# Attention over 64 tokens: keys or queries projected for four tiles at once behind both score halves

## Chip, cores, metric

The kernel runs on all 8 cores of one Trainium2 chip. Each core computes an eighth of the batch. The metric is the device time in microseconds of the slowest core, as the median of several runs.

## What is computed

For 512 sequences of 64 tokens with 128 features: eight heads of width 32, softmax attention in float32, a residual projection, and a relu.

```python
Q = jnp.einsum('bnd,hdk->bhnk', x, W_Q)
K = jnp.einsum('bnd,hdk->bhnk', x, W_K)
V = jnp.einsum('bnd,hdk->bhnk', x, W_V)
scores = jnp.einsum('bhnk,bhmk->bhnm', Q, K) * SCALE
attn = jax.nn.softmax(scores, axis=-1)
ctx = jnp.einsum('bhnm,bhmk->bhnk', attn, V)
ctx = ctx.transpose(0, 2, 1, 3).reshape(x.shape[0], x.shape[1], H * ATT)
return jax.nn.relu(ctx + x @ W_res)
```

## The kernel before

A core holds 4096 tokens: 32 tiles of 128 tokens (two sequences each), worked on as 16 pairs of tiles, numbered 0 to 15 (`LAST`). Each engine runs a program of its own, written out by hand; semaphores join them. A pair q passes these stations:

- **x in two parts.** x is split into a rounded high part (`round_x`: ScalarE for pairs 0 to 3, VectorE for the others) and a rest (`rest_x`, GpSimd), the weights likewise; a projection is the sum of three TensorE products (`three_products`).
- **Keys and queries** (`project_keys`, `project_queries`): six products of 256 columns each, into the two PSUM banks `kq_banks` (pair 1: `vr_banks`); ScalarE copies them to `kT` and `qT`.
- **Scores** in two halves (`first_scores`, `second_scores`). A half is 16 small float32 products, which the chip runs as 32 products with 32 weight loads. The second half waits on `half_scored`, that is until the first has finished. The first waits until VectorE has shifted the scores of the pair before.
- **Maximum, shift, turn.** VectorE takes the row maxima, subtracts them and turns 32 x 32 blocks (`turn_blocks`). ScalarE takes the exponential. Then 16 DMAs of 64 KB move the blocks of two pairs to other partitions: `SP_BLOCKS` from SyncE's queue, `POOL_BLOCKS` from GpSimd's. For the last two pairs TensorE turns the scores instead (`transpose`).
- **Values and residual** (`project_vr`): six products of 512 columns into `vr_banks`; ScalarE copies them to `v_blocks` (a ring of 4) and `res_sb` (a ring of `R_RING`).
- **Attend**: 32 float32 products of 32 queries each (64 products and 64 weight loads on the chip); for pairs in `WIDE` it is 16 of 64 queries (32 on the chip). Into `ctx_banks`; pair 13 and pair 15 use `kq_banks` and `score_banks`.
- **Finish.** VectorE divides by the sums (`context`), GpSimd adds the residual, ScalarE takes the relu, SyncE stores. The last pair goes tile by tile: VectorE adds, ScalarE takes the relu (`finish_last`) and issues the last store.

TensorE's order is the function `step`. Step s computes the scores of pair s; from step 5 (`LAG`) on it first attends to pair s - 5. Steps 1 to 4 have no attend. In step 0 filler products (`keep_busy`) stand in for work. Step 15 holds attends 10 and 11, step 16 attends 12 to 15.

An attend waits for the values, for the moves (even pairs), and for the scaling of the pair before. Each wait stands in the order of its engine's program: what follows it on that engine waits too.

## Time and profile before

| | before |
|---|---|
| runs | 107.7, 107.78, 108.53 us; median 107.78 |
| profiled execution | 108.61 us; span of its slowest core (core 2) 106.8 us |
| spans of the cores | 104.7 to 106.8 us |
| granted TensorE clock, mean | 0.980 to 0.993 of full speed |
| busy: TensorE, VectorE, ScalarE, GpSimd | 91%, 72%, 72%, 55% |

The span runs from the first to the last instruction of a core; the execution has 1.8 us more around it. The timelines and the chain are those of core 2 unless a core is named. Both give starts in microseconds from the span's start. The chain counts a product from the end of the one before, the timeline from its own start, so the two differ by up to 0.15 us at a place. A row `PE` is a TensorE product, `PEld` its weight load. "Idle before" names what ended the idle time as the profile infers it from semaphores. "q8 instruction" is the queue that brings TensorE's program into the engine.

### The profile page before, as it was taken

How to read it: one execution, taken by the hardware profiler on the slowest of the kernel's cores; microseconds unless marked ns; L12 is line 12 of the kernel's file. 1: busy time of each engine (PE TensorE's matmuls, PEld its weight loads, DVE VectorE, ACT ScalarE, POOL GpSimd, SP SyncE). 2: the span in 40 equal slices, each digit the busy share in tenths (PEclk: the TensorE clock that was granted, in tenths of full speed). 3: DMA queues.
4: the chain of work that ended last, by engine and by line, in shares of the span. 5: the costliest groups of instructions: out<-in, count | busy, mean ns of one | idle time of the engine just before them, and what ended most of it. 6: DMA issues, size and time to landing. Idle time of an engine off the chain costs nothing.

```text
span 106.8 us, 5257 instructions; the slowest of 8 cores (104.7 to 106.8 us)
## 1 busy us (share of the span) xinstructions
PE 96.7 (91%) x2338; PEld 78.5 (73%) x2338; DVE 76.9 (72%) x101; ACT 76.9 (72%) x150; POOL 58.3 (55%) x92
## 2 busy tenths in 40 slices
PE   5998999999999999999999999999999999994600
PEld 2576787977978787878888888887878887783500
DVE  1622998989895979797979797988888752933730
ACT  4103566988988696979697979797979775795240
POOL 7006977392299079706971597339530953417410
PEclk9999999999999999999999999999999999999975
DMA  2869910065244406527462656373635663445624
GB/s 68 233 113 165 351 58 6 0 174 176 49 124 152 110 22 150 174 68 216 124 180 52 206 147 194 78 217 92 187 88 155 157 184 86 135 142 183 209 98 109
DMA packets 10167, 14.50 MB, mean 136 GB/s; under 512 B 2112, under 2 KB 6720, under 8 KB 10016
## 3 DMA queue, kind: packets, MB, share of 16 engines
q1 hardware_dynamic: 8512, 11.15, 37.4%
q0 software_dynamic: 1344, 2.76, 9.6%
q8 instruction: 18, 0.29, 1.4%
q10 hardware_dynamic: 288, 0.26, 1.0%
q14 instruction: 5, 0.04, 0.2%
HBM read 2.62 MB, written 4.19 MB: 64 GB/s over the span
## 4 chain that ended last, share of the span: by engine, by line
PE 89%; DVE 2%; ACT 2%; issue 1%; POOLq 1%
PE kq_banks L294 26%; PE vr_banks L294 21%; PE score_banks L331 19%; PE ctx_banks L397 14%; PE ctx_banks L405 6%; DVE context_sb L609 1%; POOLq L52 1%; PE kq_banks L397 1%; PE score_banks L374 1%; PE kq_banks L374 1%; ACT out_sb L505 1%; ACT out_sb L510 1%; ACT qT L460 1%; DVE inv_sum L603 1%; DVE zeros L653 0%
## 5 line engine op out<-in xcount | busy, mean ns | idle before, releaser
L477 ACT ACTIVATE v_blocks<-vr_banks 64x256 f32<-64x256 f32 x60 | 23.1, 385 | 10.6 <-PE vr_banks L294 9.6
L574 DVE TENSOR_REDUCE row_max<-score_banks 128x16 f32<-128x1024 f32 x16 | 19.6, 1224 | 12.2 <-PE score_banks L331 11.0
L261 POOL TENSOR_TENSOR out_sb<-res_sb,context_sb 128x512 f32<-128x512 f32 x15 | 19.2, 1282 | 15.1 <-DVE context_sb L609 14.4
L244 POOL TENSOR_TENSOR x_lo<-x_in,x_hi 128x256 fp32r<-128x256 f32 x15 | 11.0, 738 | 23.8 <-DVE x_hi L637 17.7
L331 PE MATMUL score_banks<-kT,qT 32*64 32x64 f32 x1024 | 22.2, 223 | 0.7 <-ACT qT L460 0.2
L177 POOL DMA_DIRECT2D probs_t<-probs x42 | 21.0, 506 | 3.3 <-ACT probs L490 3.3
L331 PEld LDWEIGHTS score_banks<-kT,qT 32*64 32x64 f32 x1024 | 17.8, 132 | 5.9 <-ACT qT L460 2.0
L294 PE MATMUL kq_banks<-x_hi,w_lo 128*128 128x256 f32 x60 | 20.4, 341 | 0.0
L397 PEld LDWEIGHTS ctx_banks<-v_blocks,probs_t 128*32 128x32 f32 (+1 forms) x864 | 13.7, 111 | 6.5 <-issue 6.5
L598 DVE STREAM_TRANSPOSE turned<-shifted 128x1024 f32<-128x1024 f32 x14 | 17.4, 1245 | 0.5
L397 PE MATMUL ctx_banks<-v_blocks,probs_t 128*32 128x66 f32 (+1 forms) x864 | 16.1, 222 | 1.8 <-DVE context_sb L609 1.6
L583 DVE TENSOR_TENSOR shifted<-score_banks,row_max 128x1024 f32<-128x1024 f32 x14 | 17.1, 1224 | 0.5
L294 PE MATMUL kq_banks<-x_lo,w_hi 128*128 128x256 f32 x60 | 17.2, 286 | 0.0
L294 PE MATMUL kq_banks<-x_hi,w_hi 128*128 128x256 f32 x60 | 17.1, 286 | 0.0
L490 ACT ACTIVATE probs<-turned 128x1024 f32<-128x1024 f32 x14 | 14.7, 1050 | 0.8 <-DVE turned L598 0.8
L294 PEld LDWEIGHTS kq_banks<-x_hi,w_lo 128*128 128x128 f32 x60 | 11.7, 195 | 2.2 <-DVE w_lo L559 0.3
L460 ACT ACTIVATE qT<-kq_banks 128x512 f32<-128x512 f32 x15 | 9.0, 598 | 4.4 <-PE kq_banks L294 4.3
L294 PE MATMUL vr_banks<-w_lo,x_hi 128*128 128x512 f32 x30 | 12.0, 399 | 0.0
L294 PEld LDWEIGHTS kq_banks<-x_lo,w_hi 128*128 128x128 f32 x60 | 11.7, 195 | 0.2
L294 PE MATMUL vr_banks<-w_hi,x_lo 128*128 128x512 f32 x30 | 11.8, 394 | 0.0
L505 ACT ACTIVATE out_sb<-out_sb 128x512 f32<-128x512 f32 x15 | 9.3, 628 | 3.5 <-POOL out_sb L261 3.5
L294 PE MATMUL vr_banks<-w_hi,x_hi 128*128 128x512 f32 x30 | 11.7, 389 | 0.0
(61 smaller groups left out, 113.1 us busy)
## 6 DMA issues: line engine op xcount, KB each, us to landing
probs_t<-probs SPq DMA_DIRECT2D x70, 64.0 KB, 2.5
probs_t<-probs POOLq DMA_DIRECT2D x42, 64.0 KB, 2.2
out<-out_sb SPq DMA_DIRECT2D x5, 512.0 KB, 4.1
out<-out_sb SPq DMA_DIRECT2D x5, 256.0 KB, 3.0
x_in<-x_t SPq DMA_DIRECT2D x1, 1024.0 KB, 12.4
x_in<-x_t SPq DMA_DIRECT2D x1, 512.0 KB, 9.0
w_in<-w_t SPq DMA_DIRECT2D x2, 128.0 KB, 2.8
x_in<-x_t SPq DMA_DIRECT2D x1, 256.0 KB, 3.4
```

Source lines behind the costliest of these rows:

```text
L177: eng.dma_start(probs_t[g % P_RING][to:to + BLOCK, n, :, :, :].rearrange("p u hp k -> p (u hp k)"), probs[g % 2][BLOCK * n:BLOCK * n + BLO ...
L244: nc.gpsimd.tensor_tensor(x_lo[:, c], x_in[:, c], x_hi[:, c].bitcast(fp32), ALU.subtract).then_inc(x_split, 1)
L261: nc.gpsimd.tensor_tensor(out_sb[i][:, u, :], res_sb[q % R_RING][:, :, :], context_sb[q % C_RING][:, :, :], ALU.add).then_inc(added, 1)
L294: last = nc.tensor.matmul(psum, stationary, moving, start=(n == 0), stop=(n == 2))
L331: last = nc.tensor.matmul(score[j][N * b:N * b + N, u, 2 * c + i, :], qT[q % 2][rows, c, tok], kT[q % 2][rows, c, tok], start=True, stop=True)
L397: last = nc.tensor.matmul(ctx_of(q)[to, u].rearrange("p (j hp) e -> p j hp e", j=2)[:, :, hp, :], stationary, v_blocks[q % V_RING][:, u, n ...
L477: last = nc.scalar.activation(v_blocks[q % V_RING][64 * j:64 * j + 64, :, b, :, j, 0:ATT], v[:, :, j, :, :], ACT.Copy)
L490: nc.scalar.activation(probs[q // 2 % 2][:, :, u, :].rearrange("p c u k -> p c (u k)"), turned[q % 2][:, :, :], ACT.Exp, scale=SCALE).then ...
L505: nc.scalar.activation(o, o, ACT.Relu).then_inc(finished, 1)
L574: nc.vector.tensor_reduce(out=row_max[q % 2][:, :], in_=score_banks[:, :].rearrange("p (h k) -> p h k", k=N), axis=AX.X, op=ALU.max).then_ ...
L583: last = nc.vector.tensor_tensor(shifted[q % 2][:, :].rearrange("p (kh h k) -> p h kh k", kh=2, h=2 * H), score_banks[:, :].rearrange("p ( ...
L598: nc.vector.transpose(turned[q % 2][:, :, :].rearrange("p c q -> p (c q)"), shifted[q % 2][:, :]).then_inc(turns_made, 1)
```

## The change

- `project_group_keys` and `project_group_queries` project four tiles (two pairs, a group) at once: six products of 512 columns into all of `kq_banks`. From step 0 to step 13 every step holds one such group, keys in even steps and queries in odd ones, behind both score halves, which now always stand side by side. Pairs 0 and 1 are projected as before. ScalarE copies a group with one instruction of 1024 elements. `qT` and `kT` hold four tiles each.
- x is split one step earlier (`s + 5` for `s + 4`); `rest_x(3)` stands ahead of the splitting of the value weights.
- Step 0 ends with the keys of group 1; its second run of three filler products is gone.
- Values 14 move from step 15 to step 14, and values 15 from behind the last score half to between attend(10) and attend(11). The first score half of step 15 stands ahead of attend(10).
- Pair 15 is summed by 64 queries (`WIDE`).
- The residual ring has 5 buffers; the wait for GpSimd's sum in `copy_vr` goes by it.
- Moves: 8 from SyncE and 8 from GpSimd (before 10 and 6). All stores but the last pair's are 256 KB.
- The last pair's two relus run on VectorE.

The diff, cut to its core:

```diff
-    WIDE = {LAST - 1}
-    SINGLE_STORES = range(LAST - 5, LAST)
-    V_RING, R_RING, C_RING, P_RING, O_RING = 4, 4, 4, 3, 3
-    SP_BLOCKS, POOL_BLOCKS = range(10), range(10, QB * QB)
+    WIDE = {LAST - 1, LAST}
+    V_RING, R_RING, C_RING, P_RING, O_RING = 4, 5, 4, 3, 3
+    SP_BLOCKS, POOL_BLOCKS = range(8), range(8, QB * QB)
...
+        group_psum = kq_banks[:, :].rearrange("p (c n) -> p c n", c=CHUNKS)
...
                 for q in CTX_PAIRS.get(s, []):
-                    if q in SINGLE_STORES:
+                    if q < LAST:
                         store(2 * q, 2, finished, q + 1)
-                    elif q % 2 == 1 and q < LAST:
-                        store(2 * q - 2, GT, finished, q + 1)
...
-                if s + 4 < PAIRS:
-                    rest_x(s + 4)
+                if s == 0:
+                    rest_x(4)
+                if s + 5 < PAIRS:
+                    rest_x(s + 5)
...
+            def project_group_keys(g):
+                pe.wait_ge(x_split, 2 * g + 1)
+                if g == 1:
+
+                    pe.wait_ge(first_keys_copied, 1)
+                    pe.wait_ge(queries_copied, 1)
+                else:
+                    pe.wait_ge(queries_copied, query_copies(2 * g - 1))
+                for c in range(CHUNKS):
+                    last = three_products(group_psum[:, c, :], slice(c * 128, c * 128 + 128), group_columns(g), False)
+                last.then_inc(keys_projected, 1)
+
+            def project_group_queries(g):
+                pe.wait_ge(group_keys_copied, g)
+                for c in range(CHUNKS):
+                    last = three_products(group_psum[:, c, :], slice(F + c * 128, F + c * 128 + 128),
+                                          group_columns(g), False)
+                last.then_inc(queries_projected, 1)
...
-                if s < LAG:
-
+                if s < LAST:
+                    if s >= LAG:
+                        attend(s - LAG)
                     first_scores(s)
                     second_scores(s)
                     if s == 0:
                         keep_busy(3)
-                    project_keys(s + 1)
-                    project_queries(s + 1)
-                    if s == 0:
-                        keep_busy(3)
-                    else:
+                        project_keys(1)
+                        project_queries(1)
+                    if s < LAST - 1:
+                        project_group(s)
+                    if s > 0:
                         project_vr(s - 1)
-                elif s < LAST:
-                    attend(s - LAG)
+                    if s == LAST - 1:
+                        project_vr(s)
+                elif s == LAST:
                     first_scores(s)
-                    project_keys(s + 1)
-                    second_scores(s)
-                    project_queries(s + 1)
-                    project_vr(s - 1)
-                elif s == LAST:
                     attend(LAST - 5)
-                    first_scores(s)
-                    project_vr(LAST - 1)
+                    project_vr(LAST)
                     attend(LAST - 4)
                     second_scores(s)
-                    project_vr(LAST)
                     transpose(LAST - 1)
...
+            def copy_group_keys(g):
+                act.wait_ge(keys_projected, g + 2)
+
+                if g >= 2:
+                    act.wait_ge(scored, 2 * g - 2)
+                nc.scalar.activation(kT[g % 2][:, :, :], group_psum, ACT.Copy).then_inc(group_keys_copied, 1)
...
                 if q >= V_RING:
                     act.wait_ge(attended, 2 * (q - V_RING) + 2)
+                if q >= R_RING:
                     act.wait_ge(added, q - R_RING + 1)
...
-            for u in range(2):
-                finish_last(u)
             act.wait_ge(last_finished, 2)
...
+            def finish_last(u):
+                o = out_sb[LAST // 2 % O_RING][:, 2 + u, :]
+                dve.wait_ge(last_added, u + 1)
+                nc.vector.tensor_scalar(o, o, 0.0, None, ALU.max).then_inc(last_finished, 1)
```

Two places of TensorE's program show what moves. The first is one step of the running stretch (an attend, the scores, and what follows up to the next change of work). Before:

```order
L397 MATMUL ctx_banks<-v_blocks,probs_t 32x2x33 x32
L331 MATMUL score_banks<-kT,qT 64x64 x16
L294 MATMUL kq_banks<-x_hi,w_lo 128x256
L294 MATMUL kq_banks<-x_lo,w_hi 128x256
L294 MATMUL kq_banks<-x_hi,w_hi 128x256
L294 MATMUL kq_banks<-x_hi,w_lo 128x256
L294 MATMUL kq_banks<-x_lo,w_hi 128x256
L294 MATMUL kq_banks<-x_hi,w_hi 128x256
L331 MATMUL score_banks<-kT,qT 64x64 x16
```

Behind these rows stand six more like the `kq_banks` rows (the queries) and the six of the values. After, the same place:

```order
L426 MATMUL ctx_banks<-v_blocks,probs_t 32x2x33 x32
L360 MATMUL score_banks<-kT,qT 64x64 x32
L304 MATMUL kq_banks<-x_hi,w_lo 128x512
L304 MATMUL kq_banks<-x_lo,w_hi 128x512
L304 MATMUL kq_banks<-x_hi,w_hi 128x512
L304 MATMUL kq_banks<-x_hi,w_lo 128x512
L304 MATMUL kq_banks<-x_lo,w_hi 128x512
L304 MATMUL kq_banks<-x_hi,w_hi 128x512
```

The two score halves have moved together, and twelve products of 256 columns have become six of 512.

The second place is step 15 and the first half of step 16, from attend(11) on (`v_blocks3`) to attend(13) (`v_blocks1`). Before:

```order
L397 MATMUL ctx_banks<-v_blocks3,probs_t2 32x2x33 x32
L331 MATMUL score_banks<-kT1,qT1 64x64 x16
L294 MATMUL vr_banks<-w_lo,x_hi 128x512
L294 MATMUL vr_banks<-w_hi,x_lo 128x512
L294 MATMUL vr_banks<-w_hi,x_hi 128x512
L294 MATMUL vr_banks<-w_lo,x_hi 128x512
L294 MATMUL vr_banks<-w_hi,x_lo 128x512
L294 MATMUL vr_banks<-w_hi,x_hi 128x512
L374 MATMUL kq_banks<-identity,shifted0 128x128 x8
L397 MATMUL ctx_banks<-v_blocks0,probs_t0 32x2x33 x32
L374 MATMUL score_banks<-identity,shifted1 128x128 x8
L397 MATMUL kq_banks<-v_blocks1,probs_t0 32x2x33 x32
```

After, from attend(11) to the program's end:

```order
L426 MATMUL ctx_banks<-v_blocks3,probs_t2 32x2x33 x32
L360 MATMUL score_banks<-kT1,qT1 64x64 x16
L403 MATMUL kq_banks<-identity,shifted0 128x128 x8
L426 MATMUL ctx_banks<-v_blocks0,probs_t0 32x2x33 x32
L403 MATMUL score_banks<-identity,shifted1 128x128 x8
L426 MATMUL kq_banks<-v_blocks1,probs_t0 32x2x33 x32
L426 MATMUL ctx_banks<-v_blocks2,probs_t1 64x2x33 x16
L426 MATMUL score_banks<-v_blocks3,probs_t1 64x2x33 x16
L52 UNCONDITIONAL_BRANCH
```

The values of pair 15 no longer stand between the last score half and the transpose of pair 14, and the program ends with two attends of 16 rows in place of one of 16 and one of 32.

## Rows read from the trace of the kernel before

**Rows 1.** The page: busy time and instructions by engine; the chain's shares.

```profile
PE 96.7 (91%) x2338; PEld 78.5 (73%) x2338; DVE 76.9 (72%) x101; ACT 76.9 (72%) x150; POOL 58.3 (55%) x92
...
PE 89%; DVE 2%; ACT 2%; issue 1%; POOLq 1%
```

**Rows 2.** Chain in order of time, step 13: start us, length us, piece.

```profile
74.59 1.07 PE ctx_banks L397 x64
75.66 0.62 PE score_banks L331 x32
76.28 0.91 PE kq_banks L294 x6
...
78.72 1.38 PE vr_banks L294 x6
```

**Rows 3.** The same chain: steps 0, 1 and 2, values of pair 14.

```profile
12.13 0.67 PE ctx_banks L405 x3
...
12.81 0.74 PE score_banks L331 x32
...
17.30 0.67 PE score_banks L331 x32
...
18.70 1.62 PE kq_banks L294 x12
...
87.29 1.59 PE kq_banks L294 x6
```

**Rows 4.** TensorE's timeline, tail: start us, length us, operation, idle before.

```profile
89.88 0.69 PE L331 MATMUL score_banks<-kT,qT 32*64 32x64 f32 x32
...
93.28 1.27 PE L397 MATMUL ctx_banks<-v_blocks,probs_t 128*32 128x66 f32 x64 [0.25 <-issue]
94.49 1.09 PE L374 MATMUL score_banks<-identity,shifted 128*128 128x128 f32 x8
95.51 1.14 PE L397 MATMUL kq_banks<-v_blocks,probs_t 128*32 128x66 f32 x64
98.24 1.16 PE L397 MATMUL ctx_banks<-v_blocks,probs_t 128*64 128x66 f32 x32 [1.59 <-DVE context_sb L609]
99.33 1.14 PE L397 MATMUL score_banks<-v_blocks,probs_t 128*32 128x66 f32 x64
```

**Rows 5.** The page, queue of instruction blocks: packets, MB, share.

```profile
q8 instruction: 18, 0.29, 1.4%
```

**Rows 6.** DMA queues, 95.0 to 95.2 us: instruction blocks.

```profile
q8 instruction: 1, 0.02, 51.9%
```

**Rows 7.** DMA queues, 73.9 to 74.1 us: instruction blocks.

```profile
q8 instruction: 1, 0.02, 50.0%
```

**Rows 8.** TensorE's timeline on core 5, attend(12) and attend(14).

```profile
92.89 1.14 PE L397 MATMUL ctx_banks<-v_blocks,probs_t 128*32 128x66 f32 x64
...
97.22 1.16 PE L397 MATMUL ctx_banks<-v_blocks,probs_t 128*64 128x66 f32 x32 [0.84 <-ACT probs_t L496]
```

**Rows 9.** VectorE's timeline, tail: shift of pair 15, last sum.

```profile
92.17 1.23 DVE L589 TENSOR_TENSOR shifted<-score_banks,row_max 128x1024 f32<-128x1024 f32 x1
...
102.06 0.42 DVE L632 TENSOR_TENSOR out_sb<-vr_banks,context_sb 128x256 f32<-128x256 f32 x1
```

**Rows 10.** ScalarE's timeline, tail: the last two relus.

```profile
102.39 0.70 ACT L510 ACTIVATE out_sb<-out_sb 128x256 f32<-128x256 f32 x2
```

**Rows 11.** Groups by line: busy us, mean ns of one, idle.

```profile
L460 ACT ACTIVATE qT<-kq_banks 128x512 f32<-128x512 f32 x15 | 9.0, 598 | 4.4 <-PE kq_banks L294 4.3
...
L637 DVE CAST x_hi<-x_in 128x256 fp32r<-128x256 f32 x12 | 3.4, 282 | 0.0
```

**Rows 12.** Line 177, moves: ns min/median/max, first and last start us.

```profile
L177 SPq DMA_DIRECT2D probs_t<-probs x70: 507/592/2070, 20.5 to 91.2; - x70
L177 POOL DMA_DIRECT2D probs_t<-probs x42: 498/498/679, 20.8 to 86.3; - x42
...
DMA to landing us min/median/max: 1.9/2.4/4.0
```

More of the change, by code:

```diff
@@ L67, in build_attention_program @@
         x_lo = sb("x_lo", [128, TOKENS], fp32r)
-        qT = [sb(f"qT{i}", [128, CHUNKS, PAIR]) for i in range(2)]
-        kT = [sb(f"kT{i}", [128, CHUNKS, PAIR]) for i in range(2)]
+        qT = [sb(f"qT{i}", [128, CHUNKS, 2 * PAIR]) for i in range(2)]
+        kT = [sb(f"kT{i}", [128, CHUNKS, 2 * PAIR]) for i in range(2)]
         row_max = [sb(f"row_max{i}", [128, 2 * H]) for i in range(2)]
@@ L142, in query_psum, with group_columns, query_copies @@
             return (vr_banks if q == 1 else kq_banks)[:, 512:1024].rearrange("p (c n) -> p c n", c=CHUNKS)
+        group_psum = kq_banks[:, :].rearrange("p (c n) -> p c n", c=CHUNKS)
+        def group_columns(g):
+            return slice(2 * g * PAIR, 2 * (g + 1) * PAIR)
+        def query_copies(q):
+            return q + 1 if q < 2 else q // 2 + 2
         def vr_psum(q):
@@ L211, in _ @@
             for i in range(O_RING):
-                stores = sum(3 if g == groups - 1 else 2 if 2 * g in SINGLE_STORES else 1
-                             for g in range(i, groups, O_RING))
+                stores = 2 * len(range(i, groups, O_RING)) + (1 if (groups - 1) % O_RING == i else 0)
                 sp.wait_ge(stored[i], 16 * stores)
@@ L277, in _ @@
             rest_x(2)
+            rest_x(3)
             split_vr_weights()
@@ L320, in project_queries, with project_group @@
                 last.then_inc(queries_projected, 1)
+            def project_group_keys(g):
[14 more added lines that the diff above has]
+                last.then_inc(queries_projected, 1)
+            def project_group(s):
+                if s % 2 == 0:
+                    project_group_keys(s // 2 + 1)
+                else:
+                    project_group_queries(s // 2 + 1)
             def score_rows(q, i):
@@ L526, in step @@
                         finish(q)
-                if 1 <= s < LAST:
-                    copy_keys(s + 1)
-                    copy_queries(s + 1)
+                if s % 2 == 0 and 2 <= s < LAST - 1:
+                    copy_group_keys(s // 2 + 1)
+                elif s % 2 == 1 and s < LAST - 1:
+                    copy_group_queries(s // 2 + 1)
             a, b = X_LOADS[0]
@@ L536, in _ @@
             round_x(2)
+            round_x(3)
             copy_keys(1)
             copy_queries(1)
-            round_x(3)
+            copy_group_keys(1)
             for s in range(PAIRS):
@@ L569, in copy_first_keys @@
                 dve.wait_ge(keys_projected, 1)
-                nc.vector.tensor_copy(kT[0][:, :, :], key_psum(0)).then_inc(first_keys_copied, 1)
+                nc.vector.tensor_copy(kT[0][:, :, columns(0)], key_psum(0)).then_inc(first_keys_copied, 1)
             def maxima(q):
@@ L649, in step @@
                     turn_blocks(s)
-                if s + 4 < PAIRS:
-                    round_x(s + 4)
+                if s == 0:
+                    round_x(4)
+                if s + 5 < PAIRS:
+                    round_x(s + 5)
             nc.vector.memset(zeros[:, :], 0.0).then_inc(zeros_set, 1)
```

35 lines of the change are left out of this document (14 added, 21 removed).

## The prediction

> **What bounds the kernel now.** I read the chain of waits first. TensorE holds 89% of it, and its own work fills the span [rows 1]. The other engines hold next to nothing of the chain. So I price the change in TensorE's time, stage by stage, and ask of the others only whether they deliver before TensorE wants it.
>
> The chain splits into four stretches. From step 5 on every step takes 5.51 us: attend 1.07, half the scores 0.62, keys 0.91, the other half 0.62, queries 0.91, values and residual 1.38, one behind the other with nothing between, as step 13 shows [rows 2]. Steps 1 to 4 have no attend. There both score halves stand side by side and take 1.40 (17.30 to 18.70), not 1.24, because the second half must wait for the first to finish; the twelve key and query products behind them take 1.62, and with values the step is 4.4 [rows 3]. Step 0 ends in three filler products, and step 1 starts at 12.81 [rows 3]. Last comes the tail, from step 15 (attend(10) at 85.5 to 85.6, that is 74.59 plus two steps) to the end at 106.8.
>
> The tail holds the one large gap. attend(13) starts at 95.51 and attend(14) only at 98.24, though an attend takes 1.07: 1.6 us of nothing [rows 4]. What attend(14) waits for by the code (pair 14's exponentials, its values, pair 12's scaling) was all there before. The instruction queue explains it. It loads TensorE's program in 18 blocks of together 0.29 MB, 16 KB each [rows 5]; 2338 products with as many weight loads [rows 1] make some 260 instructions a block. One such load begins in the 0.2 us from 95.0 [rows 6], just ahead of the gap. I take the gap as the wait for that block. Its boundary then lies ahead of attend(14). The boundary before it is 256 instructions back: attend(13) is 128, the transpose of pair 15 is 16, waits are 3, so it falls 17 instructions into attend(12), which starts at 93.28 [rows 4]. On entering one block the next is asked for, and 98.24 - 93.28 = 4.96 us later it can run. On core 5 the same two rows are 4.33 us apart [rows 8]. I use 5.0, with 4.3 to 5.1 as bounds. In a running step the load comes ahead of time. The load asked for at the boundary 13 instructions into attend(8), which starts at 74.59 [rows 2], begins at 73.9 to 74.1 already [rows 7]. In the tail a load began 1.7 us behind its boundary (93.28 to 95.0), so this one was asked for at about 72.3, when the twelve query and value products (24 instructions, 2.3 us) were still to run. The sequencer reads ahead, by 24 + 13 = 37 instructions at least, where no wait bars it.
>
> **The change, part by part.**
>
> *Keys or queries of four tiles.* Instead of six products of 256 columns after each score half there are six of 512 after both halves. The before kernel has this shape once: values of pair 14, six products of 512 behind scores, 1.59 [rows 3]. A step becomes 1.07 + 1.40 + 1.59 + 1.38 = 5.44, say 5.45, against 5.51, so -0.06: the two switches saved are nearly paid back by the wait between the halves. Steps 5 to 13: -0.54. Steps 1 to 4: 1.62 becomes 1.59, together -0.12. Step 0 now ends in the first group of keys, 1.39 behind other projections (as the values do [rows 2]), from 12.13 to 13.52, in place of filler: +0.71 against 12.81 [rows 3]. Step 14 projects values 13 and 14 and no keys: 5.45, -0.06. Sum: +0.71 - 0.12 - 0.54 - 0.06 = 0.0; step 15 starts when it did.
>
> *Who must deliver.* ScalarE's copy of 1024 elements lies between one copy of 512, 0.6, and two [rows 11]; I take 1.05, nearer the upper end. With copy of values, exponential and relu ahead of it, it ends about 5.1 us into a step, and the next scores start at 6.5. In steps 1 and 3 the cover is 0.2 us; if it is gone the price is what is missing, twice. VectorE has its score at 2.5 us into the step and ends the shift at 5.0, again against 6.5. GpSimd issues two more moves per two steps, 2 x 0.498 = 1.0 us, and SyncE two fewer of 0.59 and up [rows 12]. GpSimd is busy 55% [rows 1], so 1.0 in 10.9 fits. What queues behind its moves is one x rest, wanted a step and a half later; if that cover were gone, keys would wait 1.0 every other step, 5 in all. All of this I cost at 0. The stores of 256 KB add one issue per two pairs to SyncE, which has just been relieved of two: 0.
>
> *Step 15.* Before: attend(10), a score half, values 14, attend(11), and the second half at 89.88. After: half, attend(10), values 15, attend(11): 0.62 + 1.07 + 1.5 + 1.07, the second half again at about 89.85. But values 15 no longer follow it, and the fifth residual buffer lets ScalarE copy values 14 as soon as attend(10) is done.
>
> *Block boundaries in the tail.* They sit at fixed counts from the program's start. After has 119 products fewer (84 projections, 3 fillers, 32 in pair 15), 238 instructions, and 7 waits fewer: 245. Of the old count from the gap's boundary to the end, 197, nothing is left, so that boundary is gone. The one before it moves to 208 ahead of the end, 53 instructions into attend(13); the next to the 25th of the 64 of the second score half; the next to the 38th of attend(10). I take a lead of 64, between the 37 shown and the 104 back to the wait ahead of step 15's scores. The sequencer then enters that last block 0.4 us into step 15, at 85.9, so the next can run at 90.9. It is wanted at 89.85 + 0.25 = 90.1. Forecast: a stop of 0.8 there (bounds: 0 if it leads by 104 and a load takes 4.3; 1.5 if it reads nothing ahead). The following block is asked for at 90.9 and comes at 95.9.
>
> *The tail.* The second half ends at 91.3. VectorE needs 2.5 from there, maximum and shift at 1.23 each: 93.85. Before, attend(11)'s scaling stood ahead of them and the shift ended at 92.17 + 1.23 = 93.40 [rows 9]. Before, the transpose of pair 15 started at 94.49 only, because attend(12) stood ahead of it and had to wait for the last moves: SyncE issued its tenth at 91.2 and landing takes 1.9 at least [rows 12], so 93.28. Now SyncE's eighth is out some 1.3 us earlier and GpSimd's at 86.3 + 1.0; with the longest landing, 4.0, that one is there at 91.3. attend(12) runs at about 92.2, and the transpose at 93.9. attend(13) follows 1.02 later, at 94.9, meets its boundary at 95.35 and stops 0.55. attend(14) 96.5, attend(15) 97.6, against 99.33: -1.73.
>
> *Pair 15 by 64 queries.* Pair 14 is summed like that now: 32 products from 98.24 to 99.33, 1.09, against 1.07 for 64 narrow ones [rows 2, 4]. Halving the count saves no time in itself: 0. Its worth is the 64 instructions counted above.
>
> *Last relus on VectorE.* Before, the last sum ended at 102.06 + 0.42 = 102.48 and ScalarE's relus at 103.09 [rows 9, 10], queued behind pair 14's relu. After, two relus of 256 elements stand in VectorE's own chain, between 0.28 (a cast of that size [rows 11]) and 0.42 (the sum of that size [rows 9]): 0.3 each. The last sum lies 102.48 - 99.33 = 3.15 behind the start of attend(15): 97.6 + 3.15 + 0.6 = 101.35, against 103.09. So -1.74; from there to the end nothing changes (3.7 us).
>
> **Sum.** Stages up to step 15 0.0, tail -1.75. The profiled execution took 108.61 (span 106.8); the runs have their median at 107.78. I take the difference as it is: 107.78 - 1.75 = 106.0.
>
> **Rivals.** (1) No stop at all: the sequencer is far enough ahead, or loads take 4.3. Then the shift ends at 93.2 to 93.4, attend(13) starts at 94.5, attend(15) at 96.6, and 2.7 are saved: 105.0. For it: core 5's 4.33. Against: 4.96 on core 2, the slowest, which sets the time.
> (2) The gap before attend(14) is not the block, and stays. Then the tail of rival 1 with 1.6 added: 106.6. For it: the rows put the gap down to a wait on VectorE's scaling. The Trainium skill, "Runtime: NRT & Kernel Launch", section Instruction fetch mechanics, says the program is streamed in 16 KiB blocks and that crossing a boundary is mostly hidden. By that rule this rival holds; the block size agrees with the trace (0.29 MB in 18), the hiding does not at this one place (1.6 us).
> (3) Slower: block loads bind in the dense part. attend and both score halves are now 256 instructions within 2.5 us, before they were spread over 3.2. If the sequencer did not read ahead, the block entered 8 instructions into an attend of the steady stretch would be left 3.4 us later, 1.6 before its successor comes, the next one 4.3 later (0.7), and the two tail stops would grow by 0.6: 106.0 + 2.9 = 108.9. It decides from a lead under some 10 instructions or a load of over 6.5 us. Against: the load that came ahead [rows 7], and before passed 256 instructions in 3.2 us at 74.6 with no gap.
>
> **How the numbers follow.** Forecast 0.47 (own range 105.4 to 106.8), rival 1 0.25 (104.6 to 105.4), rival 2 0.12 (106.2 to 107.0), rival 3 0.08; 0.08 is for a delivery that I costed at 0 and that misses (107 to 108). Range: 104.6 leaves out little of rival 1, 107.2 leaves out rival 3 and the misses. One per cent, what a measurement of this kernel can tell from none, is 106.7. Below it lie 0.42 of the forecast, rival 1 and 0.05 of rival 2: 0.72. Within it the forecast's upper edge, the rest of rival 2, the misses and 0.02 of rival 3: 0.22. Slower by over 1% is the rest of rival 3: 0.06.
>
> **What would show it.** Steps of 5.45 from step 5 on with 1.40 from first to last score; step 1 at 13.5; 17 blocks loaded; a stop of about 0.8 inside the second score half of step 15 and one of 0.5 inside attend(13); no gap ahead of attend(14); 32 products of pair 15 in 1.09. Gaps inside attends or scores of steps 5 to 13 would mean rival 3; a gap ahead of attend(14) rival 2. The prediction falls if ScalarE's copy makes scores wait in every step, or if GpSimd's moves land late for an attend.

## Result and profile after

The changed kernel takes 107.13 us (median; 106.68 to 108.67), the kernel before 107.81 in the runs beside it: a ratio of 0.992 with a 95% interval of 0.990 to 0.995, so 0.8 us saved (0.6 to 1.1). Forecast were 106.0 and 1.8 saved. The direction and the range held, the size did not. On another chip the same pair gave 0.989 (0.985 to 0.992), 107.7 against 109.0.

Every ratio leaves out runs that took over 1.5% more than the fastest of the same kernel or had one die at a lower clock: so the first profiled execution of the changed kernel, where core 0's clock fell in the tail, and six of the twelve runs called "later loads wait" below, whose median with them, 108.61, is that of the kernel before (108.60). Most rows below are from a second profile of the changed kernel: 107.78 us, span of the slowest core (core 2) 106.0.

The page of that profile: busy time, block loads, shares of the chain [rows 1, 5].

```profile
PE 94.0 (89%) x2218; PEld 73.2 (69%) x2219; DVE 79.9 (75%) x103; ACT 75.7 (71%) x134; POOL 65.1 (61%) x106
...
q8 instruction: 17, 0.28, 1.5%
...
PE 70%; POOL 8%; DMA 7%; DVE 5%; issue 4%; SPq 1%; ACT 0%
```

TensorE has 119 weight loads fewer and as many products fewer (the record of one product is missing), and 17 blocks in place of 18. But it holds 70% of the chain, not 89%: GpSimd and a DMA have entered it. The chain in order of time (start us, length us, piece) shows where. First its beginning, up to the keys of group 2 [rows 3]:

```profile
2.19 7.37 DMA x_in<-x_t
...
10.08 1.44 POOL x_lo L252 x2
...
12.15 1.29 POOL w_lo L259
13.45 1.07 POOL v_blocks L236
...
17.65 1.39 POOL x_lo L252 x2
...
19.08 1.65 PE kq_banks L304 x6
```

The tokens of pairs 2 and 3 took 7.37 us to land, GpSimd splits them, then the value weights, clears buffers and splits pairs 4 and 5, and TensorE waits for these in step 2. Now step 13 of the same chain [rows 2]:

```profile
74.79 1.07 PE ctx_banks L426 x64
75.86 0.67 PE score_banks L360 x32
...
76.57 0.69 PE score_banks L360 x32
77.26 1.58 PE kq_banks L304 x6
78.85 1.36 PE vr_banks L304 x6
80.21 1.07 PE ctx_banks L426 x64
```

From attend to attend it is 80.21 - 74.79 = 5.42, and 1.40 from the first score to the keys. TensorE's timeline in the tail of this core [rows 4]:

```profile
89.89 0.98 PE L360 MATMUL score_banks<-kT,qT 32*64 32x64 f32 x32
90.80 1.09 PE L403 MATMUL kq_banks<-identity,shifted 128*128 128x128 f32 x8
92.21 1.14 PE L426 MATMUL ctx_banks<-v_blocks,probs_t 128*32 128x66 f32 x64 [0.32 <-issue]
93.45 1.09 PE L403 MATMUL score_banks<-identity,shifted 128*128 128x128 f32 x8
94.48 0.65 PE L426 MATMUL kq_banks<-v_blocks,probs_t 128*32 128x66 f32 x26
96.64 0.78 PE L426 MATMUL kq_banks<-v_blocks,probs_t 128*32 128x66 f32 x38 [1.50 <-issue]
97.35 1.16 PE L426 MATMUL ctx_banks<-v_blocks,probs_t 128*64 128x66 f32 x32
98.34 1.11 PE L426 MATMUL score_banks<-v_blocks,probs_t 128*64 128x66 f32 x32
```

The gap ahead of attend(14) is gone, and attend(13) stops after 26 products, that is ahead of its 53rd instruction. VectorE's timeline in the same stretch, scalings of pairs 13 and 14 and the last two relus [rows 9]:

```profile
97.76 0.69 DVE L638 TENSOR_TENSOR context_sb<-kq_banks,inv_sum 128x512 f32<-128x512 f32 x1
...
98.85 0.69 DVE L638 TENSOR_TENSOR context_sb<-ctx_banks,inv_sum 128x512 f32<-128x512 f32 x1
...
100.61 0.56 DVE L667 TENSOR_SCALAR out_sb<-out_sb 128x256 f32<-128x256 f32 x1
...
102.23 0.29 DVE L667 TENSOR_SCALAR out_sb<-out_sb 128x256 f32<-128x256 f32 x1
```

GpSimd's timeline, the sums of pairs 13 and 14:

```profile
98.53 2.49 POOL L269 TENSOR_TENSOR out_sb<-res_sb,context_sb 128x512 f32<-128x512 f32 x2 [2.72 <-DVE context_sb L638]
```

ScalarE's timeline, the relu of pair 14 [rows 10]:

```profile
101.05 0.63 ACT L539 ACTIVATE out_sb<-out_sb 128x512 f32<-128x512 f32 x1 [0.59 <-POOL out_sb L269]
```

GpSimd adds pairs 13 and 14 back to back; ScalarE's relu of pair 14 follows at 101.05, its store at 101.70. VectorE has hardly a pause from 97.46 to the end of its last relu at 102.52.

By stage, as a mean over the cores of two profiles each (before: the first and one more, below; after: without core 0 of the first). An attend's last product is taken at its start, a store at its issue:

| stage, us | before | after | difference | predicted |
|---|---|---|---|---|
| to the first score product | 8.23 | 8.07 | -0.16 | 0 |
| from there to attend(0) | 22.15 | 22.71 | +0.56 | +0.59 |
| attend(0) to the start of step 15 | 55.18 | 54.33 | -0.85 | -0.60 |
| start of step 15 to attend(13)'s last product | 10.77 | 10.76 | -0.01 | -0.07 |
| from there to the store of pair 14 | 5.75 | 4.51 | -1.24 | -1.67 |
| from there to the end | 3.95 | 4.30 | +0.35 | with the line above |
| span | 106.03 | 104.68 | -1.35 | -1.75 |

### The profile page after: what moved, and what is told of

It reads as the page before. It is cut to its first block, busy times and chain, and to the rows that moved or that the text cites. A ratio compares the mean times of both kernels' runs of the same rounds, so it can differ in the third digit from the quotient of the medians.

```text
span 106.9 us, 4994 instructions; the slowest of 8 cores (102.9 to 106.9 us)
## 1 busy us (share of the span) xinstructions
PE 95.0 (89%) x2218; PEld 74.3 (70%) x2219; DVE 80.1 (75%) x103; ACT 75.7 (71%) x134; POOL 65.0 (61%) x106
## 4 chain that ended last, share of the span: by engine, by line
PE 76%; DVE 10%; ACT 6%; issue 4%
PE kq_banks L304 21%; PE score_banks L360 18%; PE vr_banks L304 17%; PE ctx_banks L426 12%; PE ctx_banks L434 4%; ACT v_blocks L511 4%; DVE shifted L612 2%; DVE row_max L603 2%; DVE x_hi L671 2%; PE kq_banks L426 2%; PE score_banks L403 1%; DVE turned L627 1%; ACT res_sb L515 1%; PE score_banks L426 1%; DVE context_sb L651 1%
## 5 line engine op out<-in xcount | busy, mean ns | idle before, releaser
L188 POOL DMA_DIRECT2D probs_t<-probs x56 | 27.8, 503 | 2.4 <-ACT probs L524 2.4
L252 POOL TENSOR_TENSOR x_lo<-x_in,x_hi 128x256 fp32r<-128x256 f32 x15 | 10.9, 733 | 16.3 <-DVE x_hi L671 9.3
L304 PE MATMUL kq_banks<-x_hi,w_lo 128*128 128x512 f32 (+1 forms) x32 | 14.2, 445 | 0.0
L304 PE MATMUL kq_banks<-x_lo,w_hi 128*128 128x512 f32 (+1 forms) x32 | 12.6, 393 | 0.0
L304 PE MATMUL kq_banks<-x_hi,w_hi 128*128 128x512 f32 (+1 forms) x32 | 12.4, 387 | 0.0
L304 PE MATMUL vr_banks<-w_hi,x_lo 128*128 128x512 f32 x30 | 11.7, 390 | 0.0
L304 PE MATMUL vr_banks<-w_hi,x_hi 128*128 128x512 f32 x30 | 11.7, 389 | 0.0
L638 DVE TENSOR_TENSOR context_sb<-ctx_banks,inv_sum 128x512 f32<-128x512 f32 x14 | 9.7, 691 | 0.5
L493 ACT ACTIVATE qT<-kq_banks 128x1024 f32<-128x1024 f32 x7 | 7.2, 1027 | 3.6 <-PE kq_banks L304 3.6
L489 ACT ACTIVATE kT<-kq_banks 128x1024 f32<-128x1024 f32 x7 | 7.2, 1026 | 3.1 <-PE kq_banks L304 3.1
```

The lines of the kernel that those rows point to most:

```text
L188: eng.dma_start(probs_t[g % P_RING][to:to + BLOCK, n, :, :, :].rearrange("p u hp k -> p (u hp k)"), probs[g % 2][BLOCK * n:BLOCK * n + BLO ...
L252: nc.gpsimd.tensor_tensor(x_lo[:, c], x_in[:, c], x_hi[:, c].bitcast(fp32), ALU.subtract).then_inc(x_split, 1)
L304: last = nc.tensor.matmul(psum, stationary, moving, start=(n == 0), stop=(n == 2))
L638: nc.vector.tensor_tensor(context_sb[q % C_RING][:, :, :].rearrange("p u (h k) -> p u h k", h=H), ctx_of(q)[:, :, :, 0:ATT], inv_sum[q % 2 ...
```

## Experiments

Ratios are to the kernel before on the same chip. Of longer edits the main lines are shown, with `...` for the others.

| run | ratio | 95% interval |
|---|---|---|
| changed kernel again | 0.989 | 0.985 to 0.992 |
| buffers cleared early | 0.991 | 0.988 to 0.994 |
| pairs 2, 3 loaded first | 0.991 | 0.987 to 0.995 |
| later loads wait | 0.993 | 0.988 to 0.997 |
| pair 15 by 32 queries | 0.991 | 0.987 to 0.995 |
| fillers ahead of attend(15) | 0.989 | 0.985 to 0.993 |
| last relus on ScalarE | 0.991 | 0.988 to 0.995 |
| loads first, one relu on ScalarE | 0.986 | 0.982 to 0.991 |
| pair 14's sum on VectorE | 0.991 | 0.988 to 0.994 |
| that and later loads wait | 0.990 | 0.987 to 0.994 |
| before, blocks shifted | 1.006 | 1.003 to 1.010 |
| before again | 1.002 | 0.999 to 1.005 |

The intervals of all runs built on the changed kernel overlap; what they tell is in their traces.

### The two kernels again

No edit.

> The changed kernel itself, nothing edited, as the measure for the three runs beside it. Theory A (clearing the value buffers early, pair 15 by 32 queries and the relus on ScalarE changed nothing that ends last): it has their ratio to the kernel before, 0.990 to 0.992. Theory B (they gained or lost something): 0.985 or below, or 0.996 and above.

Theory A, just past its range: 0.989, and none of the edits that follow moved the time clear of it.

> The kernel before itself, nothing edited, for a second profile of it and the span of each core in every execution. Theory A (the gap ahead of attend(14) differs from core to core and from run to run, 1.0 to 1.9 us in the first profile, and the core that I read, the slowest, had one of the longest): the gaps lie between 1.0 and 2.0 again with a mean of about 1.4, on other cores than then; from the start of step 15 to the end the cores take 20.5 us in the mean and the slowest of the eight 0.5 to 0.9 more. Theory B (the gap is the same on each core in most executions, 1.7 to 1.9): mean 1.7 or more, 20.9 and above on most cores. The time itself is that of the kernel before, 0.997 to 1.003.

The gap ahead of attend(14) was 0.2 on core 1, 2.6 on core 2 and 1.1 to 1.7 on the others. TensorE's timeline in this second profile of the kernel before, attend(13) and attend(14) on core 1:

```profile
95.75 1.13 PE L397 MATMUL kq_banks<-v_blocks,probs_t 128*32 128x66 f32 x64 [0.19 <-ACT probs_t L496]
96.93 1.16 PE L397 MATMUL ctx_banks<-v_blocks,probs_t 128*64 128x66 f32 x32
```

The same on core 2:

```profile
94.85 1.14 PE L397 MATMUL kq_banks<-v_blocks,probs_t 128*32 128x66 f32 x64
98.45 1.16 PE L397 MATMUL ctx_banks<-v_blocks,probs_t 128*64 128x66 f32 x32 [2.47 <-issue]
```

Mean 1.44 (first profile 1.42, there 1.0 to 1.9), tail 20.46 in the mean (20.48). In the first profile core 2 had 1.76 and a tail of 21.26. So it is theory A for the gap, but not for the slowest core, core 0 this time, whose tail of 20.75 lies only 0.3 above the mean. What differs between equal programs is the block's arrival: it could run 3.4 to 5.6 us after the one before was entered.

### Is the gap a block?

```diff
-            keep_busy(8)
+            keep_busy(5)
+            for _ in range(29):
+                nc.tensor.matmul(ctx_banks[0:32, 0:64], zeros[:, 0:32], zeros[:, 0:64], start=True, stop=True)
             project_keys(0)
```

> The kernel before with one edit at its very start: three of the first eight filler products become 29 small ones (32 weight columns, 64 columns), so that every instruction behind them stands 52 places later in TensorE's program and every block boundary 52 instructions earlier in the work. Nothing else is changed, nothing is left out. Theory A (the gap ahead of attend(14) is the wait for an instruction block): the boundary at the 17th instruction of attend(12) moves ahead of the wait for the moves, into the second score half of step 15, which is entered at about 90.4 us; the next block can run 5 us later, at 95.4, and is wanted at about 96.2, inside attend(13). So the gap of 1.6 us ahead of attend(14) goes, with at most 0.3 at the new place, and the median falls by 1.2 to 1.7, from 107.8 to 106.1 to 106.6. A stop of up to 1.1 at the new place ahead of the second half, should the block ahead of it be late too, would leave 0.5 of that: 107.3. Theory B (the gap is a wait on another engine): it stays ahead of attend(14), 107.7 to 108.0.

Theory A in cause, neither in time. Nothing but 52 instructions at the very start was added, and the gap left its place: no stop ahead of attend(14), and one inside attend(13), behind the 38th product, where the boundary now lies. TensorE's timeline on core 3:

```profile
94.63 0.78 PE L397 MATMUL kq_banks<-v_blocks,probs_t 128*32 128x66 f32 x38
96.96 0.65 PE L397 MATMUL kq_banks<-v_blocks,probs_t 128*32 128x66 f32 x26 [1.55 <-issue]
```

So the gap is the wait for a block. But on six of eight cores the stop was 1.2 to 2.0, about as long as the gap was, and the kernel got 0.6% slower. The block was entered at 89.6 to 90.9, as planned, yet the load asked for there began 3.5 to 4.5 us later on these and one more core (1.0 to 2.0 at the tail's boundary in the kernel before) and its block ran 5.7 to 7.4 us after the entry, not 5. The last moves were on their way then. Whether they, or the wait for them ahead of attend(12), held the load was not tried; on these seven cores it began 0.9 to 1.9 us after attend(12) had started, in the kernel before 1.1 to 2.1, which fits the wait.

### What ends last

```diff
-    WIDE = {LAST - 1, LAST}
+    WIDE = {LAST - 1}
```

> The changed kernel with pair 15 summed by 32 queries again: 32 products more, so 64 instructions more on TensorE, all at the very end. Theory A (TensorE stops at the boundaries of its instruction blocks): a boundary 256 instructions behind the one in attend(13) now lies 16 instructions ahead of the end, inside attend(15) behind its 56th product. The block could be entered at about 95.2 us of the span, so the next comes at about 100.2, where it is wanted at 98: a stop of about 2 us in attend(15), 18 blocks loaded, and the median at 108.6 to 109.3. Theory B (the width counts for itself): no stop there, 107.0 to 107.3.

The stop came where theory A puts it, behind the 56th or 57th product. TensorE's timeline on core 1, attend(15):

```profile
97.87 1.06 PE L426 MATMUL score_banks<-v_blocks,probs_t 128*32 128x66 f32 x57
101.44 0.32 PE L426 MATMUL score_banks<-v_blocks,probs_t 128*32 128x66 f32 x7 [2.51 <-issue]
```

On the eight cores it was 1.1 to 2.7. But the kernel was not slower by 1.5 to 2.2 us: 0.991. The last relu ended 0.6 later in the mean, the end of the span 0.05 (table below). So the end of attend(15) is not what ends last. That was tested by a delay of known size:

```diff
+                if q == LAST:
+                    for _ in range(3):
+                        nc.tensor.matmul(score_banks[:, 0:512], zeros[:, 0:128], zeros[:, :], start=True, stop=True)
```

> The changed kernel with three filler products of 512 columns (0.7 us) at the head of attend(15), behind its waits. Theory A (from the end of attend(13) on VectorE's queue sets the end, not attend(15), which is done 0.5 us for its first tile and 1.6 us for its second before VectorE comes to it): the last relu ends at most 0.3 us later, counted from the end of attend(13), and the median rises by 0 to 0.3. Theory B (the step of the prediction: the end follows the start of attend(15) by a fixed 3.75 us and the stores): it rises by 0.6 to 0.8.

Theory A: the ratio is that of the changed kernel beside it (0.989). TensorE's timeline on core 7, the slowest:

```profile
99.06 0.82 PE L420 MATMUL score_banks<-zeros 128*128 128x512 bf16 x3
99.81 1.16 PE L429 MATMUL score_banks<-v_blocks,probs_t 128*64 128x66 f32 x32
```

VectorE's timeline there, the first instruction on attend(15)'s sums:

```profile
100.54 0.21 DVE L649 RECIPROCAL inv_sum<-score_banks 128x8 f32<-128x8 f32 x1 [0.39 <-PE score_banks L429]
```

Of the 0.75 us more on TensorE VectorE waited 0.39, and got 0.27 of that back, as its first relu no longer ran beside GpSimd's sum (0.29 here, 0.56 above). The last relu ended 0.2 later in the mean, the end did not move. The other direction, an earlier last relu, by giving both relus back to ScalarE, behind its others:

```diff
...
             for q in (LAST - 4, LAST - 3, LAST - 2, LAST - 1):
                 finish(q)
+            for u in range(2):
+                finish_last(u)
...
```

> The changed kernel with the last two relus back on ScalarE, behind its four others. Theory A (the move was neutral: VectorE's two relus add 0.8 to 0.9 us to its chain, but ScalarE is done with the relu of pair 14 only at about 100.3 us and would add its two behind that): 106.9 to 107.3, and ScalarE's second relu ends within 0.2 us of where VectorE's ends now, counted from the start of attend(15). Theory B (VectorE's relus are what the tail lost): they end 0.4 us earlier, 106.5 to 106.8.

It ended 0.25 earlier, and the end came as late as before: theory A in time. With the first relu alone on ScalarE, ahead of pair 14's, and the loads of the run "pairs 2, 3 loaded first" (next section):

```diff
...
+            finish_last_act(0)
             finish(LAST - 1)
...
```

> The kernel of the run ahead of this one (pairs 2 and 3 loaded first) and a second edit: the relu of the last tile but one runs on ScalarE, ahead of the relu of pair 14, where ScalarE is idle; that of the last tile stays on VectorE. Theory A (behind attend(13) VectorE's queue of 16 instructions ends last, with 0.57 us for the first of the two relus): the last relu ends 0.4 to 0.6 us earlier, counted from the end of attend(13), and the median falls by 0.2 to 0.5 more. Theory B (the last three stores, 512 KB, end last; they land by what went before them): the relu ends earlier, the last store lands as much later behind its issue, and the time is within 0.15 of the run ahead.

The last relu ended 0.6 earlier, the end came 0.03 earlier: theory B by the trace. The ratio, 0.986, is the lowest of all, but its interval holds that of the changed kernel. In numbers, means over eight cores (the kernel before 16, the changed kernel the 15 of the stage table), in us from attend(13)'s last product:

| run | store of pair 14 | last relu ends | GpSimd's DRAIN ends | end |
|---|---|---|---|---|
| kernel before | 5.75 | 6.34 | 8.58 | 9.70 |
| changed kernel | 4.51 | 5.34 | 8.48 | 8.81 |
| pair 15 by 32 queries | 4.53 | 5.94 | 8.49 | 8.86 |
| fillers ahead of attend(15) | 4.52 | 5.54 | 8.49 | 8.80 |
| last relus on ScalarE | 4.51 | 5.09 | 8.48 | 8.83 |
| one relu on ScalarE | 4.51 | 4.73 | 8.49 | 8.78 |
| pair 14's sum on VectorE | 3.84 | 5.67 | 7.26 | 8.31 |
| that and later loads wait | 3.84 | 5.67 | 7.26 | 8.62 |

DRAIN is the instruction that closes GpSimd's program; it is taken up below. In the first six rows the end goes with the store of pair 14, not with the last relu. The edit of the last two rows moves that store. It also gives both last relus to ScalarE, and GpSimd's last sum is now that of pair 13:

```diff
...
+            def add_pair_14():
+                q, g = LAST - 1, LAST // 2
+                dve.wait_ge(scaled, q + 1)
+                dve.wait_ge(stored[g % O_RING], g // O_RING * 32)
+                nc.vector.tensor_tensor(out_sb[g % O_RING][:, 0:2, :], res_sb[q % R_RING][:, :, :],
+                                        context_sb[q % C_RING][:, :, :], ALU.add).then_inc(last_added, 1)
...
```

> The changed kernel with one edit in the last stage: the residual of pair 14 is added on VectorE, behind its scaling, and not on GpSimd behind the sum of pair 13; the relus of the last two tiles run on ScalarE, which has room then. Theory A (the end follows the end of attend(13) through GpSimd's two sums, the relu of pair 14 and its store: in seven profiles with the changed tail 4.51 us from the last product of attend(13) to the issue of that store on nearly every core, and 4.2 to 4.5 from there to the end, whatever attend(14) and attend(15) do): the store is issued 3.6 to 3.8 us behind the last product of attend(13), the last store of all at about the time it is now, and the end comes 0.2 to 0.6 earlier, a ratio of 0.984 to 0.989. Theory B (VectorE's queue, now 0.7 longer ahead of the last tiles, ends last): the end moves by less than 0.1, or comes up to 0.4 later; 0.990 to 0.994.

VectorE's timeline on core 2, the moved sum, done at 99.75:

```profile
98.97 0.78 DVE L673 TENSOR_TENSOR out_sb<-res_sb,context_sb 128x512 f32<-128x512 f32 x1
```

ScalarE's timeline there: the relus of pairs 13 and 14 without a pause between them.

```profile
99.23 1.18 ACT L544 ACTIVATE out_sb<-out_sb 128x512 f32<-128x512 f32 x2 [2.64 <-POOL out_sb L271]
```

Store 0.67 earlier, last relu 0.33 later, end 0.5 earlier: by this trace theory A. The time, 0.991, does not show it: an interval of 0.3% to either side is as large as the gain. Nor does the last row bear it out, with the same tail and a store as early: on six of its eight cores the end came at 8.7 to 8.9, as in the changed kernel.

What ends last can be read from all these traces. On every core the span ends 0.45 us after the last store has landed or 0.23 us after GpSimd's DRAIN, whichever is later. Line 52 in the second profile of the changed kernel, core 4: duration in ns, start in us.

```profile
L52 POOLq DRAIN  x1: 6027/6027/6027, 99.3 to 99.3; - x1
```

GpSimd's timeline there, its last two sums:

```profile
98.22 2.49 POOL L269 TENSOR_TENSOR out_sb<-res_sb,context_sb 128x512 f32<-128x512 f32 x2 [1.72 <-DVE context_sb L638]
```

The last store landed at 104.59, DRAIN ended at 105.37, the span at 105.60. Line 52 in the first profile of the kernel before, core 4, where the last store landed at 104.21 and the span ended at 104.67:

```profile
L52 POOLq DRAIN  x1: 4806/4806/4806, 98.8 to 98.8; - x1
```

DRAIN ended 4.66 us behind GpSimd's last sum on every core of every kernel built on the change, and 3.52 behind it in the kernel before and in its shifted form. It ended last on 5 of the 15 cores of the changed kernel in the stage table and on none of the 16 before; by the landings alone the changed kernel would end 4.11 behind the store of pair 14, so about 0.2 of the 0.35 lost there is DRAIN. In the shifted program too the two last sums follow each other without a pause, so that is not why it takes longer. GpSimd issues 56 moves in place of 42; whether they are why was not tried.

### What the start costs

In the first profile VectorE's two casts of pairs 4 and 5 took 2.29 us beside GpSimd's clearing (a cast alone takes 0.28 [rows 11]). VectorE's timeline on core 0:

```profile
13.62 2.29 DVE L671 CAST x_hi<-x_in 128x256 fp32r<-128x256 f32 x2
```

GpSimd's timeline there:

```profile
13.71 2.05 POOL L236 MEMSET v_blocks<- 128x1056 f32 x2
```

The edit clears the last two buffers early:

```diff
             set_zeros(v_blocks[:2])
+            pool.wait_ge(w_split, 2)
+            set_zeros(v_blocks[2:])
             rest_x(1)
...
             split_vr_weights()
-            set_zeros(v_blocks[2:])
```

> The changed kernel with one edit: GpSimd clears the value buffers 2 and 3 right after VectorE has split the key and query weights (some 5.3 us), where it is idle, and not behind the value weights (11.8 to 15.8 us). Nothing is left out. Theory A (VectorE's two casts of x at the end of step 0 are held up by GpSimd's clearing beside them, and the late shift of pair 1 opens the gap of 0.9 us ahead of the scores of pair 2 on four of eight cores): the two casts take 0.25 us each in place of 1.33 to 2.29 together, the gap is below 0.3 on every core, from the first score product to attend(0) it is 22.3 to 22.6 us on all cores, and the median falls by 0.5 to 0.9, from 107.1 to 106.2 to 106.6. Theory B (the casts are long by themselves or wait for x): they stay above 1.3 together, the gap stays, 107.1. Theory C (the gap goes, but the tail alone sets the time): casts short, no gap, 106.9 to 107.2.

Half of A: the casts took 0.46 to 0.52 together on seven cores, so the clearing had held them (on core 2, 1.38 together, beside GpSimd's splitting of the value weights). The Trainium skill, "SBUF — State Buffer", section Who interferes with whom, says that VectorE and GpSimd share one pair of ports and that it is held exclusively; the 2.29 against 0.48 agree. But three cores still took 23.3 to 23.9 to attend(0), from another cause. TensorE's timeline on core 5, the first product of group 1's keys:

```profile
12.36 0.50 PE L305 MATMUL kq_banks<-x_hi,w_lo 128*128 128x512 f32 x1 [1.22 <-POOL x_lo L252]
```

ScalarE's timeline there, the rounding of pairs 2 and 3:

```profile
10.39 0.73 ACT L498 ACTIVATE x_hi<-x_in 128x256 fp32r<-128x256 f32 x2 [2.66 <-DMA x_in<-x_t]
```

VectorE's timeline there, the two casts:

```profile
12.71 0.49 DVE L672 CAST x_hi<-x_in 128x256 fp32r<-128x256 f32 x2
```

The first group of keys needs pairs 2 and 3 in step 0, and there their tokens landed at 10.37. In seven profiles with the loads as the change has them, 25 of 56 cores took 22.7 to 24.1 us to attend(0), the others 22.4. Two other ways to bring these tokens in. First from ScalarE's queue, while SyncE issues pair 1, waits for them and then issues the rest:

```diff
...
+            for i in (0, 2):
+                a, b = X_LOADS[i]
+                act.dma_start(x_in[:, a:b], x_t[:, a:b]).then_inc(x_loaded[i], 16)
```

> The changed kernel with one edit in its loads: the tokens of pairs 2 and 3 are loaded from ScalarE's queue, right behind those of pair 0, and SyncE issues the value weights and the tokens of pairs 4 to 15 only when they have landed. Nothing is left out. In the profiles so far these tokens landed between 5.7 and 10.9 us, and where it was 9.6 or later, it took 22.9 to 24.1 us from the first score product to attend(0), else 22.36. The kernel before took 22.0 to 22.5 whenever they landed. Theory A (the change put the first group of keys, which needs pairs 2 and 3, ahead of these tokens): they land by 8 us on every core, 22.3 to 22.5 us on all eight, no gap ahead of step 1 or 2, and the median falls by 0.3 to 0.7 against the changed kernel beside it. Theory B (the start is absorbed, the stops in the tail of other cores set the time): 22.4 on all cores as well, but the median within 0.2 of it. Theory C (the tokens land late for another reason than their place in the queue): some cores still above 22.9.

They landed by 6.7 on every core and the stretch was 22.35 to 22.6. But the first score product came at 8.74 in the mean (8.13): the query weights, now loaded beside 256 KB more, landed at 4.6 to 6.4 (3.9 to 5.5 in three profiles without the edit). That made 31.14 against 30.74 to attend(0), nothing gained. Second, by a wait alone:

```diff
                 if i == 2:
+                    sp.wait_ge(x_loaded[2], 16)
                     sp.dma_start(w_in[:, 2 * F:], w_t[:, 2 * F:]).then_inc(w_loaded[2], 16)
```

> The changed kernel with one wait more: SyncE issues the value weights and the tokens of pairs 4 to 15 only when those of pairs 2 and 3 have landed; nothing is loaded ahead of the key and query weights that was not before (loading pairs 2 and 3 from ScalarE's queue had brought them in by 6.9 us, but the first score product came 0.6 us later). Theory A (these tokens land late because of the 1.75 MB that the queue issues right behind them): they land by 8.5 us on every core, first score product at 8.1 us as before in the mean, from there to attend(0) 22.36 on all but one or two cores (22.8 in the mean of the profiles so far), and the median falls by 0.2 to 0.5, to a ratio of 0.985 to 0.989. Theory B (they land late because of what other cores load): still past 9.5 us on two to four cores, ratio 0.989 to 0.992.

The tokens landed by 7.2 on every core, the first score product came at 8.12, and still four cores needed 22.65 to 23.24: now the value weights landed at 10.8 to 11.7 there, GpSimd split them late, and its clearing fell on VectorE's casts again. No gain in time is shown. The chain of core 0, VectorE's two casts:

```profile
13.54 2.36 DVE x_hi L672 x2
```

> The two edits of the runs ahead of this one together (pair 14's sum on VectorE with the last relus on ScalarE; the later loads wait for pairs 2 and 3). Theory A (start and tail add up, being at the two ends of one chain on TensorE): the sum of the two gains, 0.4 to 1.0 us below the changed kernel, a ratio of 0.980 to 0.986. Theory B (the slowest core is set by its block stops and takes back what it gains): no more than the better of the two alone.

0.990, no better than the parts; one core took 25.1 to attend(0). This decides between A and B as little as the parts did: inconclusive.

## Where the prediction held and where it failed

**Steps: held.** 5.42 us where 5.45 was forecast. Rival 3, a stop at nearly every block, did not come; there were stops of 0.4 to 1.0 on none to three cores of a profile, most at one boundary near 56 us.

**Boundaries: held in place, rough in size.** 17 blocks; no gap ahead of attend(14), so rival 2 is out; a stop behind exactly 26 products of attend(13), where 53 instructions were counted; 0.57 in the mean of the first profile (seven cores), 0.9 in the second, 0.55 forecast. In the second score half 0.8 was forecast; it was 0.3 or less in the first profile and up to 0.7 in the second. Rival 1, no stop at all, held on single cores only. One count does not come out of its own terms: 256 - 128 - 16 - 3 leaves 109, which is 19 instructions into attend(12) and not 17; by the traces it is 17, as the ninth product comes late there on six of 16 cores, and nothing hung on the two.

**Pair 15 by 64 queries: held** (1.0 to 1.1 for 32 products), and the 64 instructions it saves would have put a boundary into attend(15); that stop did not show in the time.

**Deliveries "all at 0", and the +0.71 of step 0: the sum held by luck, its working did not.** On cores where the tokens of pairs 2 and 3 came in time the stretch to attend(0) grew by 0.2 to 0.4, on the others by 0.5 to 2.1. I had read core 2, where they had landed at 5.6. The prediction's list of who must deliver to step 0 has ScalarE's copy, VectorE's shift and GpSimd's moves, but not the load and not GpSimd's clearing beside VectorE's casts.

**"Last relus on VectorE", 2 x 0.3, and "from there to the end nothing changes": mis-sized.** 0.56 and 0.29, since the first runs beside GpSimd's sum, and VectorE, without the pauses that the gap had given it, comes to attend(15) late. From the start of attend(15) to the last relu it took 4.18 on core 2, not 3.75. It did not matter, since that chain does not end last: the landing of the last stores or GpSimd's DRAIN does. From the store of pair 14 on the end came 0.35 later than before, where nothing was to change: the last store is issued 0.85 behind that one and not 0.62, and DRAIN ends 4.66 behind GpSimd's last sum and not 3.52. GpSimd's two more moves, which "I cost at 0", may be behind the latter; that is not shown.

**The step that failed: "I take the difference as it is: 107.78 - 1.75".** The tail, -1.75 in the sum, measured -0.90. For the changed kernel the forecast had 19.55 us from step 15 to the end; it took 19.57 in the mean of the table's 15 cores. What was subtracted from was wrong. The 1.75 was read on core 2 in one profiled execution, with a tail of 21.26 us and a gap of 1.76. That execution (108.61) was 0.8 above the median to which I applied it, and the mean core had a tail of 20.48 and a gap of 1.42; besides, from the store of pair 14 to the end core 2 took 4.28 and the mean core 3.95. The price of the gap had to be taken over the cores: 1.24 of these 1.43, less the 0.35 at the end, makes 0.9. With that, known only afterwards, in place of 1.75 the sum would be +0.59 - 0.60 - 0.90 = -0.9; 0.8 and, on the other chip, 1.2 were measured. In the timed runs of that chip the span of the mean core fell by 0.8 (105.89 to 105.08) and that of the slowest by 1.2 (107.07 to 105.88). That a gap of 1.4 ended on the slowest core of most executions is worked out from two profiles, not shown for the timed runs.

That 19.55 came so close is in part luck: attend(13) began 8.99 us into the tail in the mean, near rival 1's 8.95 and not at the forecast's 9.35, since the stop of 0.8 ahead of it was mostly missing; it took 1.92 from there to attend(14) and not 1.6, and 7.67 from attend(15) to the end and not 7.45.

The Trainium skill, "Runtime: NRT & Kernel Launch", Instruction fetch mechanics, on which rival 2 leaned, says that crossing a block is mostly hidden. In nearly all steady steps the traces agree (5.41 us a step in the median, apart from the single stops named above); in the tail a boundary cost 0.2 to 2.6 us, and the shifted program shows that it was the boundary.

## What to carry to other kernels

Read a stall that is to be removed on all cores and in more than one profile before subtracting it from a median; the core that a profile is taken on is the slowest of that execution, and has more than its share of such stalls. When a stall of the busiest engine goes away, follow what is released behind it to the end of every engine's program: here 512 KB of stores, or GpSimd's last sum and the DRAIN behind it, set the end, and the product that came last did not. A projection that is drawn forward also draws forward its load.

## What the runs showed of the hardware

- In the tail a block of TensorE's program could run 3.4 to 5.6 us after the entry into the one before it (two profiles of the kernel before), 5.0 to 6.3 in the changed kernel where it stopped, and 5.7 to 7.4 where it stopped in the run with the shifted program, where the load began up to 4.5 us after the entry. What delays the load stays open.
- The same load of 256 KB, issued at 2.2 us on every core, landed between 5.6 and 10.9 us.
- Two casts of 128 x 256 that take 0.48 us together took 2.29 and 2.36 beside GpSimd's clearing of two buffers of 128 x 1056.
- The relu of 256 elements on VectorE took 0.56 beside GpSimd's sum and 0.29 without it.
- Of three last stores of together 512 KB the last landed 2.9 to 4.1 us after the first was issued, whether the last was issued 0.4 or 0.9 us behind it.
- DRAIN, which closes GpSimd's program, ended 3.52 us behind the engine's last sum in the kernel before and 4.66 in the changed one, to within 0.01 on every core. The span ended no earlier than 0.23 after it.
